# Last stage of a fused two-layer FFN kernel: three chunks of down products ahead of the adapters instead of five, and GpSimd's second-half addition two groups later

**Trace summary.** One profiled execution on the slowest core, in us unless ns is written; L12 is line 12 of the kernel. 1 busy time (PEld: TensorE's weight loads), 2 busy tenths in 40 slices (PEclk: granted clock), 3 DMA queues, 4 the chain that ended last, 5 costly groups with the idle time before them and its releaser, 6 DMA issues.

```text
span 417.8 us, 8677 instructions
## 1 busy us (share of the span) xinstructions
PE 405.1 (97%) x2947; PEld 332.8 (80%) x2947; DVE 317.3 (76%) x733; ACT 251.5 (60%) x552; POOL 192.0 (46%) x194
## 2 busy tenths in 40 slices
PE   6889999999999999999999999999999999999996
PEld 5568788888899999999999998885675665756654
DVE  6997998997976776665666654859879788797955
ACT  3995566475356556556556554238557485584855
POOL 3410079702754454454445105637576575765110
PEclk9999999999999999999999999999999999999999
DMA  8999200000365555556566523222232323323022
GB/s 259 375 390 357 66 0 2 1 2 13 93 213 156 161 168 162 149 176 159 149 177 154 113 77 98 80 63 65 62 97 71 113 77 101 97 72 111 1 77 76
DMA packets 37291, 50.44 MB, mean 121 GB/s; under 512 B 4505, under 2 KB 30497, under 8 KB 37249
## 3 DMA queue, kind: packets, MB, share of 16 engines
q1 hardware_dynamic: 29904, 31.76, 22.3%
q0 software_dynamic: 6480, 17.70, 16.3%
q10 hardware_dynamic: 864, 0.43, 0.4%
HBM read 32.18 MB, written 17.69 MB: 119 GB/s over the span
## 4 chain that ended last, share of the span: by engine, by line
PE 78%; DVE 17%; ACT 2%; issue 1%; DMA 1%; DVEq 0%; ACTq 0%
PE bank L1179 16%; PE bank L1181 15%; PE bank L1180 15%; PE bank L1454 13%; PE bank L1469 5%; PE bank L1343 4%; DVE h L1087 3%; DVE prod L732 2%; DVE wrow L735 2%; PE bank L1381 2%; PE bank L1382 2%; PE bank L1363 2%; PE bank L1420 2%; DVE xal L1082 2%; DVE hsl L802 1%
## 5 line engine op out<-in xcount | busy, mean ns | idle before, releaser
L418 POOL DMA_INDIRECT xg<-kept,perm x71 | 68.6, 966 | 83.2 <-PE bank L1343 50.3
L1454 PE MATMUL bank<-h,wg 128*128 128x512 fp8e4 x256 | 65.3, 380 | 1.0 <-ACT ff L662 0.2
L425 POOL DMA_INDIRECT ga<-slots_out,slot x32 | 34.0, 1063 | 37.1 <-SPq L357 21.3
L1003 DVE TENSOR_TENSOR hrl<-bank,hrh 128x256 fp32r<-128x256 f32 (+1 forms) x36 | 15.1, 421 | 45.1 <-ACT hrh L601 45.1
L1179 PE MATMUL bank<-w13h,xgl 128*128 x142 | 48.9, 344 | 0.1
L1180 PE MATMUL bank<-w13l,xgh 128*128 x142 | 45.8, 322 | 0.0
L1181 PE MATMUL bank<-w13h,xgh 128*128 x142 | 45.8, 322 | 0.0
L425 POOL DMA_INDIRECT gb<-slots_out,slot x32 | 38.1, 1191 | 9.8 <-issue 9.8
L660 ACT ACTIVATE gel<-bank 128x512 bf16<-128x512 f32 x64 | 38.5, 602 | 6.7 <-PE bank L1454 3.3
L407 POOL TENSOR_SCALAR places<-cst,placef 128x72 f16<-128x72 f32 x28 | 26.4, 961 | 32.6 <-DVE placef L890 32.6
L1454 PEld LDWEIGHTS bank<-h,wg 128*128 128x128 fp8e4 x256 | 24.0, 98 | 21.4 <-DVE h L1087 2.8
(11 more groups left out here) (199 smaller groups left out, 1164.5 us busy)
## 6 DMA issues: line engine op xcount, KB each, us to landing
slots_out<-yr SPq DMA_DIRECT2D x35, 256.0 KB, 2.1
xres<-in_x SPq DMA_DIRECT2D x7, 512.0 KB, 8.2
kept<-xtr SPq DMA_DIRECT2D x7, 512.0 KB, 8.8
out_x<-fin SPq DMA_DIRECT2D x6, 512.0 KB, 2.8
w13raw<-in_rw SPq DMA_DIRECT2D x8, 352.0 KB, 5.4
w2raw<-in_rw SPq DMA_DIRECT2D x8, 256.0 KB, 6.5
wgst<-in_wgate SPq DMA_DIRECT2D x16, 128.0 KB, 2.6
xg<-kept,perm POOLq DMA_INDIRECT x71
```

Source lines behind the costliest of these rows:

```text
L418: pool.indirect_dma_start(out=xg[i % GATHERS][:, j, :], out_offset=None, in_=kept, in_offset=bass.IndirectOffsetOnAxis(perm[:, 2 * i + j:2 ...
L425: pool.indirect_dma_start(out=buf[:, g % 2, j, :], out_offset=None, in_=slots_out, in_offset=bass.IndirectOffsetOnAxis(slot[:, k, g * GT + ...
L1454: ins = pe.matmul(bank[bk][:, :], wg8[:, kk, half, c * P:(c + 1) * P], h8[:, k, kk, :], start=(kk == 0), stop=(kk == KC - 1))
```

**Starting point.**

| | before |
|---|---|
| median of 3 runs | 419.14 us (418.96 to 420.9) |
| the profiled execution's own time | 419.65 us |
| its span | 417.8 us |
| PE (TensorE) busy | 405.1 us, 97% of the span |
| PEld (weight loads) busy | 332.8 us, 80% |
| DVE (VectorE) busy | 317.3 us, 76% |
| ACT (ScalarE) busy | 251.5 us, 60% |
| POOL (GpSimd) busy | 192.0 us, 46% |
| granted TensorE clock | 0.999 of full speed |

**Computes.**

```python
# second layer, x is (128, 32, 256), one adapter number for each of the 128 batches
H = einsum('btd,od->bto', x, W)                       # W 256 x 256
xa = einsum('btd,brd->btr', x, A[adapter_idx])        # 8 adapters of rank 16
h = H + einsum('btr,bor->bto', xa, Bm[adapter_idx]) * scalings[adapter_idx][:, None, None]
ff_gate = dot(h.astype(fp8), w_gating[0].astype(fp8)) # 256 -> 1024, bf16 out
ff1 = dot(h.astype(fp8), w_gating[1].astype(fp8))
outputs = dot((gelu(ff_gate) * ff1).astype(fp8), w_linear.astype(fp8))  # 1024 -> 256
return x + outputs
```

**Patch.** The first part of the diff is in GpSimd's program: `final(g - 1, 1)` behind the gathers is taken out, and `final(g - 2, 1)` stands one iteration later, ahead of `final(g - 1, 0)`, behind a wait until the fp8 values of group g are made. The second part is in TensorE's program: chunks 3 and 4 of the first-half down products move from ahead of the adapters' down products to behind the adapters' up products. No instruction is added or removed but the wait.

```diff
             for g in range(GROUPS):
                 if g >= 1:
+                    pool.wait_ge(s("h8_ready"), (g + 1) * KC)
+                if g >= 2:
+                    final(g - 2, 1)
+                if g >= 1:
                     final(g - 1, 0)
                 if g + 2 < GROUPS:
                     gather(g + 2)
-                if 1 <= g < GROUPS - 1:
-                    final(g - 1, 1)
...
-                ffn_down(g, 0, first, range(2 if first else 0, 5))
+                ffn_down(g, 0, first, range(2 if first else 0, 3))
                 adapters_down(g + 1)
                 linear(g + 1, 0)
                 linear(g + 1, 1)
                 adapters_up(g + 1)
-                ffn_down(g, 0, first, range(5, HC))
+                ffn_down(g, 0, first, range(3, HC))
```

**After the run.** The kernel needs nearly the same time, 0.27% less.

| | before | after |
|---|---|---|
| median of 10 runs | 419.19 us | 418.31 us (417.57 to 419.42) |
| ratio to before | | 0.9973, 95% interval 0.9962 to 0.9983 |
| span of the profiled execution | 417.8 us | 416.9 us |
| four of the middle periods of the last stage | 17.40 us each | 17.15 to 17.20 us each |

The change makes the kernel faster, by about 1.1 us (0.27% of 419.19). The two medians lie 0.88 us apart; the ratio goes by all the runs, whose means (419.51 and 418.41 us) differ by 1.1.

A forecast was written before the change was run, and what follows sets the result against it. It took TensorE's order of issue to bound the last stage: 419.14 - 3.2 for closed pauses + 0.5 given back made about 416.5 us, stated as 416.7 for thin slack, range 415.7 to 418.7.

The forecast's parts named there:

- both of TensorE's pauses: Last stage, each 17.40 us period: TensorE's waits for xal and h8 both go, 0.52 us in each of five periods.
- The pause for xal: Between the last linear product and the adapters' first up product: about 0.23 us, gone once no addition runs beside xal.
- hold a second of the four combining operations: VectorE's operations on ga: a second is held beside the moved addition, and VectorE falls 0.5 to 0.9 us behind.
- the cost of this delay to TensorE: At TensorE's chunk 4, through the gelu of chunk 2: 0.1 us given back in each of five groups, 0.5 us.
- 0.4 us of slack: At TensorE's chunk 4: about 0.4 us of slack when the gelu of chunk 2 waits for VectorE.
- About 0.3 in each of the first and the last: First and last periods of the last stage: about 0.3 us gained in each as the pauses go.
- some slack was called thin: Slack behind the sum of about 416.5 us was partly thin, so the forecast was set at 416.7 us.
- The strongest way to a slower time: Last stage: back-to-back additions hold VectorE 2.3 us; six groups each lose 0.9 us against 0.5 gained: 421.5 us; slower 0.06.

**Why the prediction was wrong in size: the double addition cost four times what was set for it.**

The measured time is 1.1 us below that of before, where 2.4 were forecast: 418.31 us lies inside the stated range of 415.7 to 418.7, but the gain is less than half of the one forecast. The main cause of the outcome: the change closes both of TensorE's pauses in a period, one for xal and one for h8, worth 0.62 us, and gives about 0.40 us of it back in five periods, because the moved addition now runs right ahead of the other one (a double addition) and holds a second of VectorE's four combining operations (`ga`), and TensorE's chunk 4 waits for that. With everything left as in the changed kernel but this addition placed between xal and h8, the periods fall from 17.15 to 17.20 us to 16.76 to 16.78, and the kernel takes 416.06 us (ratio to before 0.9916, 0.9895 to 0.9938), against 0.9973 (0.9962 to 0.9983) for the change as made.

Point by point:

- That TensorE paused for xal and for h8, and that both pauses would go, was right. The estimate was 0.52 us a period, 0.23 for xal and 0.29 for h8; the period without the double addition fell by 0.62 (17.40 to 16.78). The pause for xal was read too small: with GpSimd's new order alone, which closes only that one, the same period fell by 0.37, to 17.03 us. In the kernel before, the last linear product and the first down product behind the adapters start 1.96 us apart (346.85 and 348.81), and 1.59 in the changed one (346.62 and 348.21): the late start of the adapters' first up product costs 0.23, and the product behind it then follows after 0.34 us instead of 0.23.
- That the moved addition would hold a second of the four combining operations was right: they take 3.46 us instead of 2.57, so VectorE falls 0.9 us behind, the upper end of the 0.5 to 0.9 that was given. That the loss would pass through the gelu of chunk 2 to TensorE's chunk 4 was right too; the chain of waits shows it.
- The step that failed is the cost of this delay to TensorE: "I put this at 0.1 us in each of five groups: 0.5 us". It measured 0.4 us in each of five, 2.0 us in all (17.15 to 17.20 against 16.78). By the prediction's own numbers, 0.9 us of delay against 0.4 us of slack left up to 0.5 us of stall; 0.1 goes with the lower end of the delay alone.
- "About 0.3 in each of the first and the last" period, from the closed pauses, failed for the first. The stretch ahead of the first full period lost 0.22: TensorE reached the adapters before VectorE had made xml and waited 0.55 us, a wait that the prediction had not looked for, and the down products that had filled this time now follow behind. The last period did gain 0.43 us from its closed pauses, as the kernel with the addition in VectorE's gap shows (17.21 to 16.78), but the fifth double addition falls in it, which left 0.03 (17.18).
- By these terms, 0.62 in each of five periods and 0.43 in the last, less 0.22 ahead of them and less 2.0 for the double additions, the stage gains 1.3 us (122.17 to 120.85), against 2.7 by the prediction's terms (about 2.4 were forecast, as some slack was called thin). The measured ratio of 0.9973 makes it 1.1 us.
- The strongest way to a slower time, in which VectorE is held for the whole 2.3 us of both additions and ScalarE never catches up, did not come: ScalarE recovers during the transposes behind chunk 5 (the gelu of chunk 2 starts 1.42 us behind the start of its up products, against 0.68 before, but that of chunk 7 only 1.10, against 1.04), and the adapters' chain isn't late (xal is done at 346.41 us, and TensorE's first product with it starts at 347.08).

The two parts of the change are not separate gains that add up. The split of the down products alone made the kernel slower, by 0.24% (ratio 1.0024, 1.0013 to 1.0036): it moved xal 0.44 us earlier, right onto the start of the addition, xal took 1.73 us instead of 1.31, and the pause before the adapters' up products grew by 0.40 us while the one for h8 (0.29 us) went. GpSimd's new order alone also made it slower, by 0.18% (1.0018, 1.0006 to 1.0030): it freed xal, which gained 0.37 us a period, but paid 0.57 at chunk 4. Together they gain, since xal then starts early and unheld and the long tail covers h8.

How the addition holds VectorE is shown by the durations: xal takes 0.69 us with no addition beside it, 1.31 us when it starts 0.42 us behind the start of an addition of 1.18, and 1.73 us when both start together. In both cases it ends about 0.55 us behind the addition, and the addition takes 1.18 us, against 1.16 in VectorE's gap, so xal waits for it rather than shares with it. The Trainium skill, page "SBUF — State Buffer", section "SBUF: two separate sides", says that VectorE and GpSimd arbitrate for a pair of ports as "an exclusive lock, not a bandwidth split", held for a whole instruction, which concerns VectorE's operations with two inputs in SBUF; xal and the combining operations are such, and the traces agree, with these three durations.

**What to carry to other kernels.**

When work on GpSimd is moved off one VectorE operation, ask which VectorE operation it lands on, how much slack that one has to the engine that bounds the stage, and put in the measured hold (here 0.9 us against 0.4 of slack) whole. The best place is a gap that VectorE has anyway, reached by a wait on the operation in front of that gap: here 1.3 us between the low part of the adapters and h8, for an addition of 1.16. A reordering that moves one operation earlier also moves it against the fixed work of other engines, so each part of a two-part change can lose alone.

**What the runs showed that I had not expected.**

- Starting xal 0.44 us earlier gained nothing at all: with the addition still in place it ended at the same distance behind that addition (347.88 us, the addition's end at 347.32), as the end of an operation that is held goes by the end of the other engine's, and not by its own start.
- GpSimd seems to be held in return: the two additions back to back take 1.32 and 1.33 us instead of 1.16. The first starts 0.16 us behind the start of a combining operation of 0.47 us, and the second while the next combining operation, which the first had held, is still running. In the kernel before, an addition that started 0.34 us behind such a start took 1.16. No run separates this from another cause. These are lines of the timeline after, in windows around them:

```profile
349.02 0.47 DVE L1055 SCALAR_TENSOR_TENSOR ga<-ga,prob,xres 128x256 f32<-128x256 f32 x1
...
349.18 1.32 POOL L440 TENSOR_TENSOR fin<-xm,ob 128x512 f32<-128x512 f32 x1 [3.06 <-DVE h L1089]
349.41 1.37 DVE L1055 SCALAR_TENSOR_TENSOR ga<-ga,prob,xres 128x256 f32<-128x256 f32 x1
...
350.47 1.33 POOL L440 TENSOR_TENSOR fin<-xm,ob 128x512 f32<-128x512 f32 x1
```

and of the timeline before:

```profile
350.01 0.48 DVE L1053 SCALAR_TENSOR_TENSOR ga<-ga,prob,xres 128x256 f32<-128x256 f32 x1
...
350.35 1.16 POOL L440 TENSOR_TENSOR fin<-xm,ob 128x512 f32<-128x512 f32 x1 [3.65 <-ACT ob L668]
```
